# Four transformer layers on one core: where attention 0 divides its probabilities, how it multiplies by the values, and three smaller moves

**Profile.** One profiled execution on the slowest core, in us unless ns is written; L12 is line 12 of the kernel. 1 busy time (PEld: TensorE's weight loads), 2 busy tenths in 40 slices (PEclk: granted clock), 3 DMA queues, 4 the chain that ended last, 5 costly groups with the idle time before them and its releaser, 6 DMA issues.

```text
span 851.6 us, 19147 instructions
## 1 busy us (share of the span) xinstructions
PE 578.1 (68%) x5772; PEld 398.2 (47%) x5772; DVE 535.4 (63%) x1653; ACT 399.6 (47%) x893; POOL 256.2 (30%) x515
## 2 busy tenths in 40 slices
PE   4689999996788857888513322599998027884352
PEld 3478787884344444555201101366665015652221
DVE  2477676763677746777688885366675663335673
ACT  1346565562312226666427654555554013545674
POOL 2111111111555533332124226333331113333420
PEclk9989999996999958889755555599999556986556
DMA  8422222220000023343000001133331013550001
GB/s 241 119 63 63 62 62 62 62 56 10 1 0 0 0 57 90 90 107 97 11 0 0 0 0 26 40 91 86 92 88 29 0 29 101 146 149 13 0 2 49
DMA packets 103973, 46.73 MB, mean 55 GB/s; under 512 B 84144, under 2 KB 93424, under 8 KB 103920
## 3 DMA queue, kind: packets, MB, share of 16 engines
q1 hardware_dynamic: 103920, 46.09, 21.7%
HBM read 26.13 MB, written 19.92 MB: 54 GB/s over the span
## 4 chain that ended last, share of the span: by engine, by line
PE 36%; issue 19%; DVE 18%; POOL 8%; DVEq 6%; ACT 5%; DMA 3%; POOLq 3%; SPq 1%; ACTq 0%
PE bank L484 3%; PE bank L467 2%; POOL small L1306 2%; PE bank L514 2%; PE bank L425 2%; PE bank L588 2%; PE bank L401 2%; PE bank L419 2%; DVE mx L1561 2%; PE bank L601 2%; DVE small L1393 2%; PE bank L436 2%; DMA scratch_q<-q_parts 1%; PE bank L560 1%; PE bank L616 1%
## 5 line engine op out<-in xcount | busy, mean ns | idle before, releaser
L1561 DVE TENSOR_REDUCE mx<-bank 128x4 f32<-128x512 f32 x160 | 104.0, 684 | 23.9 <-PE bank L425 22.1
L876 ACT ACTIVATE probs<-bank 128x512 f32<-128x512 f32 x160 | 90.9, 595 | 52.3 <-PE bank L446 49.3
L1186 POOL TENSOR_TENSOR stats<-stats,half_neg 128x1 f32<-128x1 f32 x48 | 26.5, 552 | 184.5 <-DVE stats L1532 177.1
L484 PE MATMUL bank<-probs,v_slot 128*9 128x128 f32 x1024 | 44.9, 291 | 3.1 <-ACT probs L876 0.6
L1576 DVE SCALAR_TENSOR_TENSOR resid<-bank,w_bias_cols,q_parts 128x128 f32<-128x128 f32 x48 | 16.8, 351 | 47.8 <-ACT q_parts L922 47.8
L908 ACT ACTIVATE xn_t<-bank 128x128 f32<-128x128 f32 x64 | 17.7, 277 | 56.6 <-PE bank L509 54.8
L509 PE MATMUL bank<-w_ident,xn 128*128 128x128 f32 x64 | 21.7, 339 | 33.0 <-DVE xn L1537 22.1
L1237 POOL CAST q_parts<-resid 128x128 bf16<-128x128 f32 x48 | 14.3, 298 | 98.8 <-DVE resid L1576 98.8
L1543 DVE TENSOR_TENSOR x_sb<-bank,x_sb 128x128 f32 (+1 forms) x64 | 18.5, 289 | 40.2 <-PE bank L588 21.8
L442 PE MATMUL bank<-stacks 48*128 48x128 bf16 x512 | 39.9, 229 | 2.5 <-DVE shift_t L1597 1.8
L446 PE MATMUL bank<-shift_t,pick_bf 64*128 64x128 bf16 x512 | 39.6, 228 | 0.0
(11 more groups left out here) (297 smaller groups left out, 1734.4 us busy)
## 6 DMA issues: line engine op xcount, KB each, us to landing
stacks<-scratch_k SPq DMA_DIRECT2D x64, 96.0 KB, 2.2
stacks<-scratch_q SPq DMA_DIRECT2D x64, 96.0 KB, 2.2
scratch_k<-k_parts SPq DMA_DIRECT2D x48, 96.0 KB, 1.8
scratch_q<-q_parts SPq DMA_DIRECT2D x48, 96.0 KB, 1.9
scratch_k<-k_parts SPq DMA_DIRECT2D x48, 64.0 KB, 1.7
scratch_q<-q_parts SPq DMA_DIRECT2D x48, 64.0 KB, 1.7
stacks<-scratch_k SPq DMA_DIRECT2D x16, 192.0 KB, 2.7
stacks<-scratch_q SPq DMA_DIRECT2D x16, 192.0 KB, 2.5
```

The lines of the kernel that those rows point to most:

```text
L484: last = mm(bank[4][32 * j:32 * j + w, cols], v, probs[:, (s * U + u) % 4, j * T:(j + 1) * T], start=layer < 3, stop=True, skip_group_chec ...
L876: activation(probs[:, slot, :], bank[2 + u % 2][:, :], ACT.Tanh if layer == 3 else ACT.Exp, scale=float(d) ** -0.5).then_inc(sm["p"], 1)
L1186: tt(stats[:, s, 9:10], stats[:, s, 8:9], half_neg[:, :], ALU.pow).then_inc(ln_rstd, 1)
L1561: reduce(mx[:, sM, at * UNIT:(at + 1) * UNIT], bank[u % 2][:, :].rearrange("p (h k) -> p h k", h=UNIT), AX.X, ALU.max).then_inc(sm["mx"], 1)
```

**Old kernel.**

- time, median of 3 runs: 854.77 us (853.94 to 856.07)
- profiled execution, its own time: 853.42 us
- span of the profile: 851.6 us
- TensorE busy: 578.1 us (68%)
- VectorE busy: 535.4 us (63%)
- ScalarE busy: 399.6 us (47%)
- GpSimd busy: 256.2 us (30%)
- chain that ended last: TensorE 36%, issue 19%, VectorE 18%, GpSimd 8%

**Task.**

```python
# layer 0: 8 heads of 64
attn = softmax(einsum('bhnd,bhmd->bhnm', q, k) * 64 ** -0.5)
x = x + einsum('bhnm,bhmd->bhnd', attn, v).reshape(B, N, 512) @ Wo + bo
# layer 1, feed-forward: FP4 block quantization, scaled by max|w| of each weight
# layer 2: 16 heads of 8, masked
scores = where(mask, -inf, einsum('bhqd,bhkd->bhqk', Q, K) / sqrt(8))
# layer 2, feed-forward: FP8 with one scale for the whole tensor
scale = 448.0 / max(amax(abs(t)), 1e-12)      # t: all 16 sequences
# layer 3: tanh attention, ternary feed-forward
```

**Change tried.** In attention 0, ScalarE's exponentials also give their sums, VectorE inverts them, and GpSimd multiplies the probabilities before TensorE turns them. The value product comes out turned, two heads in the two column halves of one bank, so that the output is no longer turned, and its bias is added to x by GpSimd. Each maximum or sum over partitions becomes a TensorE turn of a broadcast column and a VectorE reduction. The first loads are split into groups with semaphores of their own. The masks come from the host in four forms and are put into PSUM by products on quadrants. The copy of the keys goes from VectorE to ScalarE.

```diff
-        loads_ln, loads_products, later = [], [], []
+        loads_ln, loads_vv, loads_q, loads_v, later, loads_mask = [], [], [], [], [], []
...
-        mask_u8 = keep("mask_u8", a["mask"].rearrange("b q k -> q b k"), [P, B, T], U8)
+        mask_u8 = keep("mask_u8", a["mask4"], [P, B, 4 * T], U8, group=loads_mask)
...
+            def spread(dst, col):
+
+                return tr(dst, col.to_broadcast([P, P]), ident[:, :])
...
+            def masks(straight, crossed, i, s):
+
+
+                for x, dst in ((0, straight), (1, crossed)):
+                    for half in range(2):
+                        rows = slice(64 * half, 64 * half + 64)
+                        outs = slice(64 * (half ^ x), 64 * (half ^ x) + 64)
+                        mm(dst[outs, :], neg_ident[rows, rows],
+                           mask_bf[rows, s, i + x:i + x + 1, :].to_broadcast([64, UNIT, T]), start=True, stop=False,
+                           skip_group_check=True)
...
+            def values0(sm, i, s):
+
+                pe.wait_ge(L0x["v"], i + 1)
+                pe.wait_ge(sm["p"], 2 * i + 2)
+                wait(pe, sm["attT"], i)
+                for j in range(UNIT):
+                    for u in range(2):
+                        last = mm(bank[4][64 * u:64 * u + 64, j * T:(j + 1) * T], v0[:, s, 2 * j + u, 0:D0],
+                                  probs[:, (s * 2 + u) % 4, j * T:(j + 1) * T], start=True, stop=True,
+                                  skip_group_check=True)
+                last.then_inc(sm["av"], 1)
...
-                        if Po: turn_probs(sm, t - 3)
                         if Mo: scores0(sm, t - 2, sM)
                         if A: keys_values(0)
-                        if Do: out_turn()
-                        if Po: AV(0)
+                        if Po: turn_probs(sm, t - 3)
                         if A: turn_xn(); keys_values(1); query0()
-                        if Po: AV(1)
-                        if Do: out_project()
+                        if Po: values0(sm, t - 3, sP)
                         if A: keys_values(3); keys_values(2)
+                        if Po: out_project()
+                        if k == 3: spread_stats()
...
-                                              ACT.Exp, scale=float(d) ** -0.5, bias=mx[:, sM, H0 + h:H0 + h + 1])
+                                              ACT.Exp, scale=float(d) ** -0.5, bias=mx[:, sM, H0 + h:H0 + h + 1],
+                                              accum_out=rec[:, sM, H0 + h:H0 + h + 1])
...
+                    def key_copied():
+                        if on(k, 0):
+                            wait(act, sm["s"], (t - 3) * U)
+                            act.wait_ge(L0x["k_ps"], t + 1)
+                            activation(k0[:, sA, 0:512], bank[6][:, :], ACT.Copy).then_inc(L0x["k"], 1)
...
-            def weight_stats():
-
-                pool.wait_ge(prep["stats"], 1)
-                nc.gpsimd.partition_all_reduce(w_all[:, 0:4], w_stats[:, 0:4], P, bass.bass_isa.ReduceOp.max)
-                nc.gpsimd.partition_all_reduce(w_all[:, 4:6], w_stats[:, 4:6], P, bass.bass_isa.ReduceOp.add
-                                               ).then_inc(prep["all"], 1)
...
+                    def normalized(u):
+
+                        sM = (k - 2) % SLOTS
+                        pool.wait_ge(sm["sum"], 2 * (t - 2) + u + 1)
+                        w = probs_q[u][:, :].rearrange("p (h k) -> p h k", h=UNIT)
+                        tt(w, w, rec[:, sM, UNIT * u:UNIT * u + UNIT].rearrange("p (h o) -> p h o", o=1)
+                           .to_broadcast([P, UNIT, T]), ALU.mult).then_inc(sm["nm"], 1)
...
-                pool.wait_ge(prep["stats"], 2)
-                nc.gpsimd.partition_all_reduce(w_scale[:, 12:13], w_scale[:, 11:12], P,
-                                               bass.bass_isa.ReduceOp.max).then_inc(prep["all"], 1)
...
+                    def sums(u):
+                        if on(k, 2):
+                            dve.wait_ge(sm["ex"], 2 * (t - 2) + u + 1)
+                            nc.vector.reciprocal(rec[:, sM, UNIT * u:UNIT * u + UNIT],
+                                                 rec[:, sM, H0 + UNIT * u:H0 + UNIT * u + UNIT]
+                                                 ).then_inc(sm["sum"], 1)
...
                 dve.wait_ge(prep["all"], 2)
+                reduce(w_scale[:, 12:13], bank[4][:, 0:P], AX.X, ALU.max)
...
-            pipeline(dve, attention_step(0), 4, early=ffn0_step(), after=2)
+            pipeline(dve, attention_step(0), 3, early=ffn0_step(), after=1)
```

More of the change, by code:

```diff
@@ L237, in build_kernel @@
         loaded, loaded_later = sem("loaded"), sem("loaded_later")
-        loaded_ln, loaded_products = sem("loaded_ln"), sem("loaded_products")
+        loaded_ln, loaded_vv, loaded_q = sem("loaded_ln"), sem("loaded_vv"), sem("loaded_q")
+        loaded_v, loaded_mask = sem("loaded_v"), sem("loaded_mask")
         ln_var, ln_rstd = sem("ln_var"), sem("ln_rstd")
         x_done = sem("x_done")
-        n_loads, n_later, n_ln, n_products = len(loads), len(later), len(loads_ln), len(loads_products)
+        n_loads, n_later, n_ln = len(loads), len(later), len(loads_ln)
+        n_vv, n_q, n_v, n_mask = len(loads_vv), len(loads_q), len(loads_v), len(loads_mask)
         def sems(prefix, names):
@@ L303, in context @@
                 sp.dma_start(ctx_slot[:, k % SLOTS, :], a["ctxT"][:, t, :]).then_inc(slot_loaded[k % SLOTS], 16)
-            for t, group, done in ((0, loads_ln, loaded_ln), (None, loads_products, loaded_products),
-                                   (1, loads, loaded), (2, later, loaded_later)):
+            for t, group, done in ((0, loads_ln, loaded_ln), (None, loads_vv, loaded_vv), (None, loads_q, loaded_q),
+                                   (None, loads_v, loaded_v), (1, loads, loaded), (2, later, loaded_later)):
                 if t is not None:
@@ L311, in _ @@
             context(3, 3)
+            for dst, src in loads_mask:
+                sp.dma_start(dst, src).then_inc(loaded_mask, 16)
             def contexts(t, k, c):
@@ L379, in _, with spread_stats @@
             pe.wait_ge(prep["ones"], 1)
+            def spread(dst, col):
+                return tr(dst, col.to_broadcast([P, P]), ident[:, :])
+            def spread_stats():
+                pe.wait_ge(prep["stats"], 1)
+                for i in range(6):
+                    last = spread(bank[2 + i // 4][:, i % 4 * P:(i % 4 + 1) * P], w_stats[:, i:i + 1])
+                last.then_inc(prep["all"], 1)
+                pe.wait_ge(prep["stats"], 2)
             def turn_weights():
@@ L412, in turn_probs @@
                     last.then_inc(sm["st"], 1)
+            def masks(straight, crossed, i, s):
[6 more added lines that the diff above has]
+                           skip_group_check=True)
             def scores(sm, layer, n, s, v):
-                wait(pe, sm["mx"], n)
                 if layer == 2:
[L418 to L421, removed]
+                    held(pe, sm["mx"], n)
+                else:
+                    wait(pe, sm["mx"], n)
+                if layer == 2:
+                    masks(bank[0], bank[1], 0, s)
                 for j in range(UNIT):
@@ L430, in scores_t @@
             def scores_t(sm, layer, n, s, v):
-                wait(pe, sm["p"], n)
                 if layer == 2:
[L434 to L437, removed]
+                    held(pe, sm["p"], n)
+                else:
+                    wait(pe, sm["p"], n)
+                if layer == 2:
+                    masks(bank[2], bank[3], 2, s)
                 for j in range(UNIT):
@@ L463, in values @@
                 pe.wait_ge(sm["p"], n + 1)
[L464 to L471, removed]
                 if u == 0:
@@ L493, in step @@
                 def step(t, k, c):
+                    if layer == 1 and k == 0:
+                        pe.wait_ge(loaded_mask, 16 * n_mask)
                     sA, sM, sP, sD = (k % SLOTS), (k - 2) % SLOTS, (k - 3) % SLOTS, (k - 4) % SLOTS
@@ L504, in turn_xn @@
                             dst = bank[7]
[L505 to L508, removed]
+                            wait(pe, L0x["v"], t)
                         tr(dst[:, 0:T], xn[:, sA, :], ident[:, :]).then_inc(ln["xnT_ps"], 1)
@@ L543, in out_turn @@
                     def out_turn():
[L546 to L551, removed]
-                        else:
[L553 to L561, removed]
+                        pe.wait_ge(sm["ot"], t - 3)
+                        if layer == 2:
+                            wait(pe, x_done, 4 * B + t - 4)
+                        else:
+                            wait(pe, sm["att"], t - 4)
+                        for j in range(4):
+                            last = tr(bank[5][:, j * P:(j + 1) * P], att[:, sD, j * P:(j + 1) * P], ident[:, :])
+                        last.then_inc(sm["oq_ps"], 1)
                     def att_turn():
@@ L578, in out_project @@
```

(95 more changed lines are left out.)

125 lines of the change are left out of this document (59 added, 66 removed).

**Effect.** Faster: a run takes 2.8% less time than it did.

| | before | changed |
|---|---|---|
| time, median of 4 runs each | 854.36 us (853.83 to 856.07) | 830.23 us (826.71 to 835.13) |
| ratio to before, 95% interval | | 0.9718 (0.9667 to 0.9770) |
| profiled execution, its own time | 853.42 us | 826.71 us |
| span of the profile | 851.6 us | 824.3 us |

The kernel is 24.1 us faster; 53 us were forecast, and the time lies outside the range. The profiled execution of the changed kernel was the fastest of its four, so the two spans differ by 27.3 us, 3.2 more than the medians.

A forecast was written before the change was run, and what follows sets the result against it. No single engine was taken to bound the kernel; attention 0 and 2 were paced by TensorE. Feed-forward 2 16, attention 0 16, 5 and 8, attention 2 8: together 53 us, 854.8 less 53 is 802 us, range 784 to 823.

The forecast's parts named there:

- the hole of 16.15 us in feed-forward 2: Feed-forward 2, between VectorE's last maximum and scaled quantization: replacing GpSimd's partition reduction by a turn and VectorE reduction gains 16 us.
- attention 0, counted 29 us: Attention 0: 16 us from a shorter sequence, 5 from the tail, 8 from the early partition reduction and split loads.
- 16 us for the pace: Attention 0, paced by TensorE at 10.16 us a sequence: 1.5 us less TensorE work, 1.0 arriving, for 16 sequences.
- 5 for the tail: Attention 0: the pipeline is one sequence step shorter, gaining about 5 us of its thin tail.
- 8 for the early reduction and the loads: Early attention 0: the partition reduction holding GpSimd's queue 7.23 us goes and the loads are split, 8 us.
- something for ScalarE and for TensorE's wait for its turned input: Attention 0: ScalarE's key copy and eight accumulating exponentials, and TensorE's later turned input, leave 1.0 of 1.5 us.
- Forecast 8 us: Attention 2, paced by TensorE: masks go from 1.9 to about 1.3 us; 0.5 us counted for 16 sequences.
- The other side: Attention 0 slows and the tail and shorter start are lost, cancelling all gains: about 864 us; chance of slower 0.03.
- The loop over single buffers at 14 us a sequence: Attention 0: exponentials, reciprocals, GpSimd's divisions and turns share single buffers, pacing it at about 14 us; 3.8 us lost a sequence.

**Why the prediction was wrong.**

**The main cause of the gain** is attention 0: its end came 20.2 us earlier, of the 27.3 us between the traces. With every part of the change but the new course of that stage the stage ended at 208.4 us, with it at 194.0 (before: 214.3). So dividing ahead of the turn, value products in column halves, the bias on GpSimd, the key copy on ScalarE and a pipeline one step shorter are together worth 14.3 us, the earlier loads 2.4 and the turns in place of GpSimd's reduction 3.5. The masks on quadrants add 5.4 us in attention 2 and the turn in feed-forward 2 adds 3.0.

**The step that failed most: the hole of 16.15 us in feed-forward 2.** The prediction said that nothing recorded was at work there and that the partition reduction filled it. It read a row "issue" of the chain as time in which the chip waited. VectorE was busy for 12.15 of the 16.15 us, most of it with the quantization of the feed-forward layer, and the changed kernel needs as long for the same work. From VectorE's maximum to the first use of the reduced value it was 3.93 us before and is 1.10 us now. Counted 16 us, worth 3: this alone is 13 of the 26 us by which the traces missed the forecast, and with the turns alone put into the kernel before it took 846.6 us, not 831.

**The second: attention 0, counted 29 us, gave 20.2** (16 us for the pace gave 10.6 up to the sixteenth sequence, 5 for the tail 3.7, 8 for the early reduction and the loads 5.9). TensorE's savings were sized rightly: the value product takes 1.10 us (forecast 1.1), the output turn and the bias product are gone. The prediction took off something for ScalarE and for TensorE's wait for its turned input, and counted 1.0 us a sequence. It was 0.67 (10.60 to 9.93 us), since the pace passed to something that the prediction did not look at, SyncE's queue. The context of the next sequence is issued behind nine scratch writes (4.8 us), these wait for GpSimd's key parts, and the key parts now come 2.4 us later within the step. TensorE waited 10.4 us in nine waits for contexts. With the writes issued one step later and nothing else altered the kernel took 819.9 us, TensorE waited for no context, and a sequence took 8.98 us. So the gain that the change could have had there is 1.62 us a sequence, more than the 1.0 forecast. Part of it lies outside the prediction's working: it took 10.16 us for the old pace, but that is the step of three sequences in four; every fourth took 11.93 us, with waits of TensorE for VectorE, and the mean was 10.60. With the later writes the steps are even, 8.95 to 9.03 us, about 1.2 below the 10.16. The reduction over the weights' statistics, now a turn, and the earlier loads brought 2.1 us less than counted. With the turns alone GpSimd's work for the fourth sequence began only 3.6 us earlier, of 7.23 counted, since VectorE waits 1.66 us for the turns and spends about 1.1 us on its two reductions ahead of it.

**ScalarE's accumulators and GpSimd's divisions**, the first named by the prediction as what would hold the gain back, both as part of a possible loop, were a small part of the pace. With the sums left out a sequence took 10.30 us, with the divisions left out 10.04, against 9.90 with both. That less work came out slower is the clock: in three of the eleven steps of each of these two kernels the granted TensorE clock was below full (0.76 to 0.91 in the mean), in none of the changed kernel's. Over the last five of these steps, at the full clock, a sequence took 9.70 and 9.67 us against 9.92, so 0.2 to 0.25 us hung on each. With the later writes, leaving the sums out gave 0.17 us.

**Attention 2: the mechanism was right, the size off.** Forecast 8 us, measured 5.4. Sixteen quadrant products of 512 columns take about 1.4 us a sequence (four in 0.35 us, 565.88 to 566.23 us in the trace after); forecast 1.3. The step that was off is what of this arrives: a sequence became 0.39 us shorter over four of them, where 0.5 had been forecast, since TensorE starts three of the four mask groups 0.41 us later in all behind the products before them.

**The other side.** The loop over single buffers at 14 us a sequence did not come about, and GpSimd's two divisions (1.04 us each) fitted in its idle time. Its time of 864 us does not come out of its own terms either: 61 us lost in attention 0 on top of 854.8, less the 24 that the prediction counts in the other two stages, give 892.

**What to carry to other kernels.**

A row "issue" in a chain of waits says that one engine had nothing to wait for in the profile, not that the chip stood still; before a hole is counted as gain, read the timeline of all engines in it. When work moves to an engine that feeds a DMA queue, look at what is issued behind that transfer: a load that is free by its own condition is late if it stands in the same program behind a store that waits. And when taking work away makes a stage no faster, look for a wait that both kernels share: list the waits of the engine that should be the bottleneck and look for the row that was not there before. Read the granted clock of the single steps beside it, as a lower clock can hide what the missing work gave.

**What the runs showed of the hardware.**

- An accumulator output on ScalarE is a second instruction: four exponentials of 128x128 took 1.14 us without and 1.42 us with it (135.19 to 136.61 us in the trace after), and the read shows as a row of 0.19 to 0.25 us that overlaps its neighbours.
- While GpSimd multiplied on SBUF, some of VectorE's SBUF work was held up: an operation on two tiles of 128x32 took 1.07 us in all three places where it began beside a division of 1.04 us (137.00 and 136.99 us in the trace after), and 0.19 us with the divisions left out. Not all was: two short operations on statistics took 0.18 and 0.15 us in the middle of another division (132.17 and 132.42 us, the division from 131.99 to 133.03), and VectorE's reductions from PSUM took 0.68 us beside GpSimd's work as elsewhere.
- With the sums of the exponentials left out, TensorE waited 2.77 us for a context, and from the end of this wait the granted clock stood at 0.50 of full from 64 to 70 us; four float32 products of 128 columns took 2.07 us in it and 1.15 at the full clock. The runs give no rule for it: in the changed kernel a wait of 2.02 us (at 122.94 us) was followed by no fall, and with the divisions left out one of 1.90 us (at 84.94) was.
- The last stage, the same code in every kernel here, took 158.3 to 161.4 us. The granted TensorE clock in it is not the same in every trace (from 80 to 100 us behind its start 0.51 of full in the trace before and 0.65 in the trace after), so a stage by stage comparison says more about a change in attention 0 than the total does.
